# The first gathered block ahead of the third ranks, Newton steps woven into the block tables, and gates inside the one-hot matrices of the last blocks

### Which function is being tuned?

```
x = x + layernorm(attn(layernorm(x)))     # x: 4 sequences, 512 tokens, 128 wide
x = x + layernorm(ffn(layernorm(x)))
# attn(x) = x + gate * circ_corr(decay_matrix @ circ_conv(x, bind_key), unbind_key)
def ffn(x):                               # 8 experts, 512 hidden, the best 2 per token
    probs = softmax(x @ router_w)
    top_p, top_i = top_k(probs, 2)
    out = 0
    for e in range(8):
        gate_e = sum(where(top_i == e, top_p, 0))
        out += gate_e * (gelu(x @ w1[e]) @ w2[e])
    return out
```

### What does the change do?

TensorE turns block 0 and multiplies it by w1 ahead of the third ranks, and the twelve warm-up products behind those ranks are gone; block 0's second product moves behind block 1's first, and block 1's second result goes to the bank that held ranks. ScalarE's nine weight copies are split in three, between the steps of blocks 0 and 1. On VectorE the early tables are woven with the Newton steps. At the end, the matrices of the three unsent blocks carry the gate, so one PSUM area per tile takes both experts; the gates reach them through products of a matrix of ones with diagonal matrices, and the loaded second halves through a diagonal product. VectorE takes the statistics from PSUM. ScalarE normalises tiles 4 to 7 within the last two blocks, and VectorE's second addition of the input comes before the fourth piece.

```diff
 # constants
-SEL_AT = dict(zip((26, 27, 28), KEPT))
+SEL_AT = dict(zip((28, 29), KEPT))
+GATE_ROWS_AT = 26
-WARMING_LAST = 12
+W1_SPLIT = (0, 4, 7, W1_BY_ACT)
-EXP_FROM = 18
+EXP_FROM = 15
+NORMED_EARLY = (range(4, 7), range(7, 8))
 # ScalarE
+            fetch(0)
             rows_out(0)
+            fetch(1)
             gelu(0)
             rows_out(1)
+            fetch(2)
...
+                if i == BLOCKS - 2:
+                    normed_back(NORMED_EARLY[0])
+                if i == BLOCKS - 1:
+                    normed_back(NORMED_EARLY[1])
...
+            normed_back(range(NORMED_EARLY[1].stop, BY_ACT[-1][1]))
             act.wait_ge(out_done, 1)
 # TensorE
             warm_up(WARMING_AGAIN, xt_ps[:, 0, 0:P])
-            ranks(2)
-            warm_up(WARMING_LAST, xt_ps[:, 0, 0:P])
...
+            turn_rows(0)
+            up(0)
+            ranks(2)
             pe.wait_ge(table_done[0], 2)
             pe.wait_ge(w2_loaded, 16)
-            turn_rows(0)
-            up(0)
-            e = expert_of(0)
-            down(0, e)
-            turn_rows(1)
-            turn_rows(2)
-            up(1)
...
             def to_tokens(i):
...
                 for t in kept_tiles(i):
-                    blocks = kept_blocks(t)
-                    for k in range(K):
-                        pe.matmul(sel_banks[t][k], sel[i, t][:, k, :], y[i][:], start=i == blocks[0], stop=False)
+                    mm = pe.matmul(sel_banks[t], sel[i, t], y[i][:], start=i == kept_blocks(t)[0],
+                                   stop=i == BLOCKS - 1)
...
+            def gates_to_rows():
+
+                pe.wait_ge(diag_done, len(KEPT_TILES) + 1)
+                for t in KEPT_TILES:
+                    mm = pe.matmul(gate_rows[t], ones_wide, diag[t], start=True, stop=True)
+                mm.then_inc(gate_mm, 1)
+
+            def sent_rows(t):
+
+                pe.matmul(sel_banks[t], ident, yk[:, t, 0:D], start=False, stop=False)
+                mm = pe.matmul(sel_banks[t], diag[t], yk[:, t, D:2 * D], start=False, stop=t != LAST_TILE)
...
-            for i in range(1, BLOCKS):
+            for i in range(BLOCKS):
                 if i == RANKED_AFTER:
+                    wait_y(pe, 1)
                     ranks(3)
...
+                if i == 0:
+                    turn_rows(1)
                 if i + 2 < BLOCKS:
                     turn_rows(i + 2)
+                if i == GATE_ROWS_AT:
+                    gates_to_rows()
...
-            for i in KEPT[-2:]:
-                to_tokens(i)
+            to_tokens(KEPT[-2])
             pe.wait_ge(yk_loaded[KEPT_PIECE], 16)
             for t in KEPT_TILES:
-                for k in range(K):
-                    mm = pe.matmul(sel_banks[t][k], ident, yk[:, t, D * k:D * (k + 1)], start=False, stop=True)
-                mm.then_inc(sel_mm[t], 1)
+                sent_rows(t)
+            to_tokens(KEPT[-1])
 # VectorE, the sequences (run weaves its parts step by step)
-                run(choose(s, chosen_from), spread(2, s))
                 if s + 1 < SEQS:
-                    run(spread(1, s + 1))
+                    run(choose(s, chosen_from), in_turn(spread(2, s), spread(1, s + 1)))
+                else:
+                    run(choose(s, chosen_from), spread(2, s))
                 less_top(s)
-                if s == SEQS - 1:
-                    run(early_table(1))
-                run(one_over_std(s - 1), find_slots(s))
+                if s == 1:
+                    run(one_over_std(0), in_turn(find_slots(1), early_table(0)))
+                elif s == 2:
+                    run(one_over_std(1), find_slots(2))
+                else:
+                    run(one_over_std(2), in_turn(early_table(1), find_slots(3)))
                 run(exponents(s))
-                if s == 1:
-                    run(early_table(0))
 # VectorE, the matrices and the tail
...
                 for t in kept_tiles(i):
-                    one = dve.tensor_tensor(
-                        out=sel[i, t], in0=last_addr[:, t - KEPT_TILES[0], :, :], op=ALU.is_equal,
-                        in1=xg[i][:, ADDR:ADDR + 1].bitcast(I32).unsqueeze(2).broadcast_to([P, K, P]))
...
+                    dve.scalar_tensor_tensor(out=half, in0=last_addr[:, t - KEPT_TILES[0], 1, :], scalar=addr_of[i],
+                                             in1=gate_rows[t], op0=ALU.is_equal, op1=ALU.mult).then_inc(half_sel, 1)
...
+                    dve.scalar_tensor_tensor(out=sel[i, t], in0=last_addr[:, t - KEPT_TILES[0], 0, :],
+                                             scalar=addr_of[i], in1=half, op0=ALU.is_equal, op1=ALU.add) \
+                        .then_inc(sel_done, 1)
...
             def kept_together(t):
 
                 dve.wait_ge(sel_mm[t], 1)
-                at = then(dve.tensor_copy(yk[:, t, 0:D], sel_banks[t][0]))
-                passed(at)
-                dve.scalar_tensor_tensor(out=ff[:, t, :], in0=sel_banks[t][1], scalar=ex[:, t, 1:2],
-                                         in1=yk[:, t, 0:D], op0=ALU.mult, op1=ALU.add).then_inc(ff_done, 1)
-                spread_back(t, t + 1)
+                dve.bn_stats(st[3][:, t, :], sel_banks[t]).then_inc(stats_done[3], 1)
+                dve.wait_ge(stats_done[3], t + 1)
+                dve.bn_aggr(mv[3][:, t, :], st[3][:, t, :]).then_inc(aggr_done[3], 1)
...
             put_together(2)
-            put_together(3)
             dve.wait_ge(normed_by_act, 4)
             add_input(1)
+            put_together(3)
             for t in KEPT_TILES:
                 kept_together(t)
             finish_kept()
```

### What did one profiled run look like?

How to read it: one execution, slowest core, us unless ns; L and a number is a source line. 1 busy time by engine, 2 the same in 40 slices (tenths; PEclk the granted TensorE clock), 3 DMA queues, 4 the chain that set the end, 5 groups by cost and what they waited for, 6 DMA issues and landing times. The chain is left out here.

```text
span 134.2 us, 3524 instructions
## 1 busy us (share of the span) xinstructions
PE 114.7 (85%) x979; PEld 111.6 (83%) x979; DVE 89.9 (67%) x448; ACT 73.9 (55%) x197; POOL 85.7 (64%) x123
## 2 busy tenths in 40 slices
PE   6889998759939689999999899999999999999000
PEld 6779997659938689999999799999999999998000
DVE  0669698898999998579627445646554079964940
ACT  3553639743395297579545565566555555546700
POOL 5963837787787137738787877877877777453220
PEclk9999999977999999999999999999999999999955
DMA  2999999011135311343562363571111763416240
GB/s 22 260 351 383 297 297 211 26 63 58 47 81 105 92 52 52 60 120 87 136 156 62 103 157 108 155 159 57 64 59 39 196 229 83 167 52 203 78 136 21
DMA packets 19313, 17.05 MB, mean 127 GB/s; under 512 B 2336, under 2 KB 16160, under 8 KB 19296
## 3 DMA queue, kind: packets, MB, share of 16 engines
q1 hardware_dynamic: 16272, 11.96, 33.7%
q0 software_dynamic: 2208, 4.48, 9.6%
q10 hardware_dynamic: 816, 0.39, 1.3%
HBM read 10.05 MB, written 6.77 MB: 125 GB/s over the span
## 5 line engine op out<-in xcount | busy, mean ns | idle before, releaser
L554 POOL DMA_INDIRECT returned_dram<-y,xg x36 | 35.1, 975 | 12.5 <-issue 10.1
L805 PE MATMUL ret_ps<-w,hid_t 128*128 x312 | 41.2, 276 | 0.8 <-ACT hid_t L643 0.8
L536 POOL DMA_INDIRECT slots_dram<-rows,slot_of x32 | 31.1, 973 | 15.5 <-issue 8.6
L805 PEld LDWEIGHTS ret_ps<-w,hid_t 128*128 128x128 f32 x312 | 37.9, 192 | 1.1 <-issue 1.0
L793 PE MATMUL u_ps<-xg_t,w_now 128*128 128x128 f32 x160 | 21.3, 276 | 0.5 <-ACT xg_t L637 0.5
L793 PE MATMUL ret_ps<-xg_t,w_now 128*128 128x128 f32 x152 | 20.2, 276 | 0.3 <-ACT xg_t L637 0.3
L793 PEld LDWEIGHTS u_ps<-xg_t,w_now 128*128 128x128 f32 x160 | 19.5, 192 | 0.7 <-issue 0.7
L793 PEld LDWEIGHTS ret_ps<-xg_t,w_now 128*128 128x128 f32 x152 | 18.5, 192 | 0.6 <-issue 0.6
L643 ACT ACTIVATE hid_t<-u_ps 128x512 f32<-128x512 f32 x20 | 11.9, 595 | 11.6 <-PE u_ps L793 10.9
L1229 DVE COPY w_now<-w 128x512 f32 x30 | 12.5, 438 | 7.1 <-issue 4.1
L643 ACT ACTIVATE hid_t<-ret_ps 128x512 f32<-128x512 f32 x19 | 11.3, 596 | 9.7 <-PE ret_ps L793 9.7
(11 more groups left out here) (203 smaller groups left out, 194.8 us busy)
## 6 DMA issues: line engine op xcount, KB each, us to landing
xg<-slots_dram SPq DMA_DIRECT2D x39, 64.5 KB, 2.2
w<-w_dram SPq DMA_DIRECT2D x1, 2048.0 KB, 11.2
yk<-returned_dram SPq DMA_DIRECT2D x3, 512.0 KB, 4.0
x<-x_dram SPq DMA_DIRECT2D x4, 256.0 KB, 5.9
returned_dram<-y,xg POOLq DMA_INDIRECT x36, 2.2
slots_dram<-pads SPq DMA_DIRECT2D x8, 64.5 KB, 3.6
slots_dram<-rows,slot_of POOLq DMA_INDIRECT x32, 2.7
yk<-returned_dram SPq DMA_DIRECT2D x2, 256.0 KB, 3.1
```

The costliest lines, as they stand in the source:

```text
L536: pool.indirect_dma_start(out=slots, out_offset=bass.IndirectOffsetOnAxis(ap=slot_of[:, t, k:k + 1], axis=0), in_=rows[:, t, k, :], in_off ...
L554: pool.indirect_dma_start(out=returned, out_offset=bass.IndirectOffsetOnAxis(ap=xg[i][:, ADDR:ADDR + 1].bitcast(I32), axis=0), in_=y[i][:] ...
L805: mm = pe.matmul(y_ps[i % 2][:, 0:D], hid_t[i % 2][:, c, :], w2[:, bass.ds(e, 1), c, :].rearrange("p a f -> p (a f)"), start=c == 0, stop= ...
```

### How fast was the old version?

| what | value |
|---|---|
| median of three runs (lowest, highest) | 136.76 us (135.62, 138.09) |
| the profiled execution's own time | 135.94 us |
| its span in the trace | 134.2 us |
| TensorE products busy | 114.7 us (85%) |
| VectorE busy | 89.9 us (67%) |
| ScalarE busy | 73.9 us (55%) |
| GpSimd busy | 85.7 us (64%) |
| gathered block, issue to landing, median | 2.2 us |
| granted TensorE clock, 30 to 36 us, 40 to 120 us | 0.84, 1.00 |

### Did it help?

The edit saved 3.3% of the run time.

The changed kernel takes 131.59 us (131.23 to 132.84) against 136.77 us before: ratio 0.9665, 95% interval 0.956 to 0.977. That is 5.2 us less. Executions of one kernel differ by 0.5 to 3.5 us here. The profiled execution of the changed kernel was the longest of its four, 132.84 us with a span of 131.0 us (134.2 us before), so its span understates the gain.

A forecast was written before the change was run, and what follows sets the result against it. The prediction took TensorE's gapless product stream, from about 50 to about 122 us, to move everything behind its start. From 136.8 us it subtracted 3.8 us for the front and 2.2 us for the tail: 130.8 us, range 128.8 to 133.6.

The forecast's parts named there:

- The stream of TensorE bounds the kernel from about 50 us on, and its start moves everything behind it: TensorE's products: without gaps from about 50 to about 122 us, so an earlier start moves everything behind.
- Blocks 1 and 2 then wait for GpSimd's scatters, near 42.5 us: Start of blocks 1 and 2: waits for GpSimd's row scatters, 1.26 us each, and ScalarE; start near 42.5 us.
- 3.8 us for the front: Start of TensorE's stream: block 0 ahead of the ranks and twelve warm-up products dropped, gaining 3.8 us.
- The falling clock as the strongest way to the other side, with 137 us: TensorE without warm-up, waiting between 38 and 43 us: clock falls, blocks at half speed, later gathers starve the stream; about 137 us.
- The weave is needed so that the later scatters keep up: Newton steps woven into VectorE's tables: slot chain 2 to 3 us earlier, needed for later scatters to keep up.
- 2.2 us for the tail: VectorE's end: earlier addition, no copy or multiply-add for two kept tiles; 2.2 of 2.7 us counted, as ScalarE's normalisation may end last.

The follow-up runs named there:

- the tail's edits alone: Changed kernel with TensorE's old order before the blocks, ScalarE's weight copies in one piece and VectorE's old order of the sequences: 133.81 us, ratio 0.9846.
- the front without the tail: Kernel before plus block 0 ahead of the ranks, no second warm-up, split weight copies, block 1's result in the rank bank, woven tables: 133.08 us, ratio 0.9728.

### Why was the prediction right, and where its sum was not?

The main cause of the 5.2 us is an earlier product stream on TensorE and, second to it, a shorter tail. In one batch, with the kernel before at 135.68 us, the tail's edits alone took 133.81 us (1.9 us less) and the whole change 131.09 us, so the front adds 2.7 us; in their profiled executions the last product of the blocks ends at 121.41 us with the tail's edits alone and at 118.49 us with the whole change. In another batch the front without the tail took 133.08 us against 137.21 us (4.1 us less). The prediction had 3.8 us for the front and 2.2 us for the tail, 130.8 us in all, and the measured 131.59 us lies in its range.

- **The stream of TensorE bounds the kernel from about 50 us on, and its start moves everything behind it.** Right. In the changed kernel TensorE waits for no gather behind block 2. With nothing changed in the kernel before but VectorE's order, block 0 was turned at 41.42 us instead of 43.18 us, and the kernel took 133.57 us instead of 135.68 us.
- **Blocks 1 and 2 then wait for GpSimd's scatters, near 42.5 us.** Right: 42.19 us, after 1.57 us of waiting for the gather, against 46.80 us before.
- **3.8 us for the front.** This is the term that was mis-sized: 2.7 us on top of the tail. Its size hangs on the clock, which the sum left out. The granted clock is 0.50 from 42 us to about 48.7 us in one execution of the changed kernel (132.84 us) and to about 45.7 us in another (130.89 us); with seven warm-up products of TensorE in its wait for block 1 it stayed at 1.00 (130.18 us). The last product of the blocks ends 1.68, 3.45 and 4.14 us earlier in these three than in the kernel before (121.94 us), and about 0.5 us of each is the wait of block 17 for its gather, which they lack. By the medians of one batch, 130.25 us with the warm-up products and 131.09 us without, the half clock costs about 0.84 us of the missing 1.1 us; the rest is inside the scatter of the runs.
- **The falling clock as the strongest way to the other side, with 137 us.** The mechanism came, the price did not. From the turn of block 1 to that of block 4 it took 7.4 us with the long half clock, 5.9 us with the short one and 5.0 us with the clock held, so the fall cost 2.4 and 0.9 us there. No later gather starved the stream: the fourth sequence's scatters, for which GpSimd waits for ScalarE's normalised rows, moved along with the blocks (59.20, 57.59 and 56.71 us in these three). The Trainium skill ("TensorE: Matmul & The Clock Gate", section "Part 1: The HAM clock gate") says that the clock has two states, half and full, that half is the default and that activity lifts it. The rows here agree as far as they go: the granted clock is 0.50 or 1.00, with values between only where a stretch holds both, and it is 1.00 again while TensorE was busy without a pause.
- **The weave is needed so that the later scatters keep up.** Wrong. With VectorE's old order put back into the changed kernel the ratio to the kernel before was 0.9665, that of the changed kernel. No block behind block 2 waited for a gather; GpSimd waited 3.29 us for ScalarE ahead of the fourth sequence's scatters even then. What the weave does is another thing: it brings the third sequence's picks from about 39.95 to 38.2 us. In the kernel before, where block 0 stood behind the ranks, that alone took 133.57 us (2.1 us less). Block 0 ahead of the ranks takes the picks off the path, so the two gains don't add: both wait, in the end, for the scatter of tile 4, which lets block 1 start at 42.2 us with the weave and at 42.3 us without it. The reverse holds as well: with weave and tail in place and TensorE's old order the kernel took 132.92 us (ratio 0.972, against 0.967 and 0.968 of the whole change), so the early block 0, which the prediction held for the main thing, adds only 0.5 to 0.8 us to the weave, and that is inside the intervals.
- **2.2 us for the tail.** Somewhat too large: 1.9 us by time (with an interval of about 1 us to either side), but 1.3 us by the trace of the whole change and 1.5 us by that of the tail's edits alone, from the blocks' last product to VectorE's last instruction. The copy and the multiply-add are gone and the addition of the input has moved ahead of the rows, as argued. The tail is now held by the last load: TensorE waits 1.57 us for it, and VectorE 0.51 us for TensorE. The load takes 2.69 us there, and GpSimd's scatter ahead of it 3.59 us to land.

The parts add up only roughly: the front without the tail was 4.1 us faster than the kernel before in one batch, while the difference of 131.09 and 133.81 us in the other gives it 2.7 us. A part of this can be read from the profiled executions: block 17's wait of 0.53 us in the kernel before is missing with the front alone and with the tail alone, so it counts for both. The wait came in two of the four profiled kernels with TensorE's old order (0.87 us with weave and tail) and in none of the six profiled executions with the new one. What it does in the executions without a trace is not shown, and the rest lies within the intervals.

### What carries over to other kernels?

Two edits that free the same first step do not add; look for the wait behind it (here the gather of block 1, held by one scatter) before their gains are summed. When useful work replaces warm-up products, look at the granted clock of the next microseconds, not only at the gap that was closed: an earlier start at half speed gives a part of itself back, and a few products in the wait that remains can keep the clock (it stayed at 1.00 in both profiled executions that had them). In a tail, what VectorE does per tile can go into a product that TensorE makes anyway, until the load ahead of both ends last.

### What did the runs show of the hardware?

The granted clock fell after a stretch with several short waits, none longer than 1.57 us: TensorE was busy for 1.67 of the 4.0 us from 38 to 42 us, and at 0.50 from 42 us. In another execution of the same program it was busy for 1.79 us there, and the clock fell too. In the kernel before it was busy for 1.84 us in the same stretch, with one wait of 2.16 us, and the clock stayed at 1.00. These rows give no rule for when it falls. The changed kernel came back to full speed at about 48.7 us in one execution and at about 45.7 us in another, though TensorE worked without a long pause from 42.2 us on in both; the profiled time of the first was 2 us longer (132.84 against 130.89 us), in different batches.
